# A four-stage image transformer on one core: normalisations spread over earlier stages, expert products as column halves, and batched routing

## The chip, the cores and the metric

The kernel runs on one core of a Trainium2 chip. The metric is device time of one execution in microseconds (us), lower is better; the kernel before takes 742.8 us (median of 3 runs).

## The reference

128 images of 96 x 96 become 64 tokens of 64 features each; four residual blocks follow. All of it is fp32.

```python
h = tok(x)            # two Haar wavelet levels, 7 maps resized to 8 x 8, maps @ W + b
h = h + relu(flat(sigmoid((n @ Wq) (n @ Wk)^T * 8) (n @ Wv)) @ Wo)       # n = layernorm(h), 8 heads, per image
# mixture of 8 experts, top 2 by softmax of the two best logits
xn = layernorm(h) * gamma + beta
w  = scatter(softmax(top_k(xn @ Wr + br, 2)))
h  = h + sum_e w[..., e] * (gelu(xn @ W1[e] + b1[e]) @ W2[e] + b2[e])     # 64 -> 128 -> 64
h  = h + relu(batchnorm(softmax(q k^T / 64) v @ Wl + bl)) + n             # n = layernorm(h), one head
h  = h + dense_mixture(layernorm(h))  # 8 experts of three layers, gate from the mean over the images
```

## The kernel before

`h` stays on the chip as [128 partitions, 64 tiles, 64 features]: a tile is 128 tokens (two images). Every stage goes through 16 chunks of 4 tiles (512 tokens). Nothing is scheduled by a tool: for each engine the program is one list of instructions in the written order, and engines meet only at semaphores. Six PSUM banks form a ring (`plan_ring` fixes the order in which products take them and whether ACT or DVE empties them), bank 6 takes transposes, bank 7 small sums. Wide products run as two fp16 passes over a weight that is split in a high and a low part (`two_pass`, `whi` and `wlo`), with the activations normalised, split in two fp16 halves (`xcat`) and transposed (`turn16`); all products with fp32 operands go through `fmm` (L1428), which the profile names for both kinds.

**Tokens.** Eight groups of 16 images. `load_images` (L475, SP's queue) brings one image row per descriptor, 384 bytes; PE resizes rows (`tok_rows`, 4 products, K = 96), turns them (L1509) and sums over the columns (`tok_out`, 4 products of 96 x 128 x 512). DVE adds the bias (L1071), SP stores the tokens to DRAM and loads them back as `h`. Between the groups, at g = 1 to 6, run six parts of the preparation of the attention's weights; in one of them POOL takes a maximum over the partitions (L542) that scales the fp16 splits.

**A layer norm** goes statistics (DVE L1086, L1090), inverse root (POOL L566, L538, and for the mixture's norms a second, refined one, L571 to L579), scale (DVE L1102, ACT L887 in the last stage), fp16 high part (ACT L703), low part (POOL L584), transpose (PE L1542), copy out (ACT L703). Buffers are two deep, so that norm n waits for norm n-1 or n-2. Norms run two (attention) or three chunks ahead of their use.

**Attention**, per chunk on PE: q (8 products of 128 x 128 x 512), turn16 of the next chunk, v (32), turn32 (the fp32 transpose that feeds the scores, L1553), scores (32), av (64 products at N = 64). Keys are folded into q and the output projection into v by the preparation. ACT applies the sigmoid (L748). The second maximum over partitions is in chunk 0.

**Mixture of experts**, per chunk on PE: four rounds of two up products (each two fp16 passes, N = 512) of the next chunk and 8 down products of one tile of this chunk, in which the gelu output (128 hidden x 128 tokens) is the stationary operand and `w2[e]` (N = 64) moves; b2 enters by a product of the turned router weights with a block matrix (L1648, L1428 `b2blk`). DVE weighs each bank by the router weights (L1214), POOL adds the eight experts in a tree (L612, L615, L618, L622). The router's 18 steps on 128 x 32 elements stand between them on DVE.

**Softmax attention** runs the norms of its later chunks inside its own bodies; **the rest** (batch norm, the dense mixture's norms, the dense mixture) follows.

Of the kernel before, what the change touches and what calls it, by code (L numbers as in the profile page):

```python
# [19 lines left out]
F32 = mybir.dt.float32  # L20
F16 = mybir.dt.float16
# [18 lines left out]
NMAPS = 7  # L40
GROUP = 16
# [29 lines left out]
LN_STEPS = (2, 7, 2, 2)  # L71
RT_TANH = 13
RT_STEPS = 18
# [23 lines left out]
def has(ck, n, tail=2):  # L97

    assert not ck.looped or n <= tail and n >= -2
    return ck.looped or 0 <= ck.c + n < CHUNKS  # L100
# [79 lines left out]
def plan_ring(ring):  # L180
    for c in range(CHUNKS):
        ring.plan("att", c, ATT_Q + ATT_V + ATT_S)
# [26 lines left out]
def vit_tower(nc, x, tok_W, tok_b, a_Wq, a_Wk, a_Wv, a_Wo, f_gamma, f_beta, f_Wr, f_br, f_W1, f_b1, f_W2, f_b2,  # L209
# [3 lines left out]
    with ExitStack() as ctx:  # L213
# [35 lines left out]
        wtok = sb("wtok", [R, NMAPS, D])  # L249
        tokb_b = sb("tokb_b", [P, D])  # L250
        colmaps = sb("colmaps", [R, 4, 8, D])
        colmap_part = sb("colmap_part", [R, 3, 8, D])
# [3 lines left out]
        wo_a = sb("wo_a", [P, HEADS, D])  # L256
# [8 lines left out]
        b2blk = sb("b2blk", [CT * E, CT * D])  # L265
        rows = sb("rows", [48, P])
        cols = sb("cols", [P, 48])
# [15 lines left out]
        u2raw = sb("u2raw", [P, 4, D])  # L283
# [4 lines left out]
        s1wide = sb("s1wide", [P, 4, P])  # L288
        s2wide = sb("s2wide", [P, 4, D])
# [10 lines left out]
        img = stage[0:R, :].rearrange("r (g b c) -> r g b c", g=4, b=GROUP)  # L300
        zbuf = sb("zbuf", [R, 2, 4, P])
        ybuf = late[:, 2048:2048 + 4 * R]
# [3 lines left out]
        st = sb("st", [P, CT, 6])  # L306
        mv = sb("mv", [P, 2, CT, 2])
        rstd = sb("rstd", [P, 5, CT])
        xn = sb("xn", [P, CT, 2, D])
        xcat = sb("xcat", [P, CT, 2 * D], F16)  # L310
        x16 = sb("x16", [P, 2, CN], F16)
        x32 = sb("x32", [P, 2, CN])
# [5 lines left out]
        lg = sb("lg", [P, 10, CT, E])  # L318
        top = sb("top", [P, 8, CT])
        iota = sb("iota", [P, CT, E])  # L320
        wtT = sb("wtT", [CT * E, P])
        prod = late.rearrange("p (u t e d) -> p u t e d", u=2, t=CT, e=E)

        qk = sb("qk", [P, 2, 2, 256])
        vv = sb("vv", [P, 2, 256])
        sc = sb("sc", [P, 256])
        pr = sb("pr", [P, 2, 256])
# [8 lines left out]
        zs = x32.rearrange("p u n -> p (u n)")[:, 0:CN]  # L336
        shift = sb("shift", [P, 2, CT])
# [1594 lines left out]
```

## Time and profile before

| | us |
|---|---|
| median of 3 runs (748.95, 742.8, 736.81) | 742.8 |
| the profiled execution | 744.03 |
| its span in the trace | 742.2 |
| tokens, 0 to 91.87 | 91.9 |
| attention, 91.87 to 267.86 | 176.0 |
| mixture of experts, 267.86 to 468.03 | 200.2 |
| softmax attention, 468.03 to 556.66 | 88.6 |
| batch norm, dense norms, dense mixture, to the end | 185.5 |

The stages are cut where PE starts the first product of the next. The span is what the hardware profiler saw of the one profiled execution; 1.8 us lie outside it. In a row of busy time, the share of a window is an average over everything in it. The granted clock (PEclk) is 1 at TensorE's full 2.4 GHz and 0.5 at 1.2.

### The profile page before, as it was taken

What the parts mean: (1) busy time and instruction counts of PE and PEld (TensorE: products, weight loads), DVE (VectorE), ACT (ScalarE), POOL (GpSimd) and SP (SyncE); (2) the same over time, 40 slices, a digit from 0 to 9 for tenths busy, and PEclk for the clock granted to TensorE, in tenths of its full rate; (3) what the DMA queues carried; (4) which work ended last, traced back from release to release, by engine and by line L of the source; (5) the groups of instructions that cost most, each with busy time, mean ns of one, the idle gap of its engine ahead of it and who ended that gap; (6) DMA issues with size and microseconds to landing.
All of it is one profiled execution on the core that took longest, in us unless ns stands there. A gap on an engine that the chain in (4) does not pass through costs nothing.

```text
span 742.2 us, 15543 instructions
## 1 busy us (share of the span) xinstructions
PE 602.5 (81%) x5863; PEld 401.1 (54%) x5863; DVE 481.4 (65%) x1553; ACT 340.6 (46%) x621; POOL 313.6 (42%) x462
## 2 busy tenths in 40 slices
PE   2699695999999879999999999677771345899997
PEld 0254463666666648777777778565550234433332
DVE  3135375655555847787877888798958775466654
ACT  1011062565555565555554554344423576544452
POOL 8000112222222445776767576766632786230000
PEclk9969787999999989999999999867755555799999
DMA  9664200000000000000000000000000000000101
GB/s 174 131 142 100 72 2 1 2 2 3 1 3 2 2 1 1 3 1 1 1 1 1 2 1 1 2 2 1 3 2 0 0 1 1 1 22 21 24 21 29
DMA packets 34961, 14.53 MB, mean 20 GB/s; under 512 B 31996, under 2 KB 33336, under 8 KB 34888
## 3 DMA queue, kind: packets, MB, share of 16 engines
q1 hardware_dynamic: 34024, 12.84, 8.4%
q0 software_dynamic: 864, 0.71, 0.5%
q8 instruction: 47, 0.77, 0.4%
q14 instruction: 26, 0.21, 0.1%
HBM read 9.35 MB, written 4.19 MB: 18 GB/s over the span
## 4 chain that ended last, share of the span: by engine, by line
PE 46%; DVE 19%; issue 16%; POOL 13%; ACT 3%; DMA 2%; SPq 1%; POOLq 0%; DVEq 0%; ACTq 0%
PE bank L1428 41%; POOL rstd L538 6%; DVE xn L1102 5%; DVE st L1086 3%; DVE late L1214 2%; DVE mv L1090 2%; DMA stage<-in_x_dram 2%; POOL xcat L584 1%; PE bank L1542 1%; DVE lg L1181 1%; POOL rstd L566 1%; ACT arena L748 1%; PE bank L1855 1%; SPq L497 1%; DVE lg L1195 1%
## 5 line engine op out<-in xcount | busy, mean ns | idle before, releaser
L1428 PEld LDWEIGHTS bank<-w,arena 128*128 128x128 f32 x1024 | 124.4, 194 | 6.8 <-issue 0.3
L1428 PE MATMUL bank<-w,arena 128*128 128x64 f32 x1024 | 123.6, 275 | 0.0
L793 ACT ACTIVATE arena<-bank,b1c,wscale 128x512 f32<-128x512 f32 x128 | 92.3, 775 | 44.5 <-PE bank L1428 44.3
L1428 PE MATMUL bank<-x,whi 128*128 128x512 f16 (+1 forms) x256 | 86.6, 385 | 4.7 <-ACT arena L793 4.7
L538 POOL TENSOR_TENSOR rstd<-rstd,minus_half 128x4 f32<-128x4 f32 x80 | 84.6, 1057 | 6.3
L1428 PE MATMUL bank<-x,wlo 128*128 128x512 f16 (+1 forms) x256 | 86.4, 383 | 0.0
L1110 DVE COPY arena<-bank 128x512 f32<-128x512 f32 x80 | 53.6, 689 | 47.5 <-PE bank L1428 45.5
L1102 DVE TENSOR_SCALAR xn<-h,mv,rstd 128x64 f32<-128x64 f32 (+1 forms) x192 | 68.4, 418 | 22.7 <-POOL rstd L538 18.4
L1542 PE MATMUL bank<-ident,xcat 128*128 128x128 f16 x256 | 30.3, 254 | 63.6 <-POOL xcat L584 63.6
L703 ACT ACTIVATE x<-bank 128x512 f16<-128x512 f16 (+1 forms) x64 | 38.2, 597 | 93.6 <-PE bank L1428 49.3
L1214 DVE TENSOR_TENSOR late<-bank,lg 128x512 f32<-128x512 f32 x64 | 44.0, 687 | 34.0 <-PE bank L1428 34.0
L1542 PEld LDWEIGHTS bank<-ident,xcat 128*128 128x128 f16 x256 | 19.2, 111 | 83.9 <-issue 55.8
L584 POOL TENSOR_TENSOR xcat<-xn,xcat 128x256 f16<-128x256 f32 x64 | 42.8, 669 | 46.6 <-ACT xcat L703 46.6
L566 POOL TENSOR_TENSOR rstd<-mv,ln_eps 128x4 f32<-128x4 f32 x64 | 14.2, 223 | 98.0 <-DVE mv L1090 91.2
L703 ACT ACTIVATE xcat<-xn 128x256 f16<-128x256 f32 x64 | 26.8, 419 | 60.1 <-DVE xn L1102 59.6
L748 ACT ACTIVATE arena<-bank,sig_scale 128x512 f32<-128x512 f32 x64 | 38.8, 689 | 21.5 <-PE bank L1428 21.3
L1428 PE MATMUL bank<-arena 128*64 128x64 f32 (+1 forms) x1040 | 40.8, 226 | 9.5 <-ACT arena L748 9.3
L591 POOL TENSOR_TENSOR h<-h,resid 128x256 f32<-128x256 f32 x16 | 11.9, 744 | 85.1 <-ACT resid L767 85.1
L1428 PEld LDWEIGHTS bank<-arena 128*64 128x64 f32 (+1 forms) x1040 | 36.4, 139 | 18.9 <-issue 16.9
L1402 DVE SCALAR_TENSOR_TENSOR stage<-bank,neg_t,gwb 128x512 f32<-128x512 f32 x64 | 43.6, 744 | 3.3 <-PE bank L1428 1.3
L1428 PE MATMUL bank<-whi,x 128*64 128x256 f16 (+2 forms) x448 | 44.4, 252 | 1.1 <-ACT x L703 1.1
L1428 PE MATMUL bank<-wlo,x 128*64 128x256 f16 (+2 forms) x448 | 43.6, 249 | 0.0
(230 smaller groups left out, 1188.9 us busy)
## 6 DMA issues: line engine op xcount, KB each, us to landing
stage<-in_x_dram SPq DMA_DIRECT2D x8, 576.0 KB, 6.8
tokens<-late SPq DMA_DIRECT2D x8, 256.0 KB, 2.2
h<-tokens SPq DMA_DIRECT2D x8, 256.0 KB, 3.1
out_dram<-h SPq DMA_DIRECT2D x16, 128.0 KB, 2.0
arena<-in_L_ffn_W_dram SPq DMA_DIRECT2D x2, 256.0 KB
w<-in_L_ffn_W_dram POOLq DMA_DIRECT2D x1, 256.0 KB, 6.8
wo_a<-in_L_attn_Wo_dram SPq DMA_DIRECT2D x2, 128.0 KB, 8.3
arena<-in_L_ffn_W_dram SPq DMA_DIRECT2D x2, 128.0 KB
```

The costliest lines, as they stand in the source:

```text
L538: return nc.gpsimd.tensor_tensor(dst, src, minus_half_like(src), ALU.pow)
L584: nc.gpsimd.tensor_tensor(xcat[:, :, D:2 * D], xn[:, :, ck.u if stage else 0, :], xcat[:, :, 0:D], ALU.subtract).then_inc(n_split, 1)
L703: return nc.scalar.activation(dst, src, ACT.Copy)
L748: nc.scalar.activation(dst, bank_of(ck, "att", name)[:, :], func, scale=sig_scale[:, 0:1]).then_inc(act_emptied, 1)
L793: nc.scalar.activation(gbuf[:, ck.u, e, :], bank_of(ck, "up", f"e{e}")[:, :], ACT.Gelu, bias=b1c[:, e:e + 1], scale=scale_of(wscale, "W1") ...
L1086: v.bn_stats(st[:, t, :], src).then_inc(ln_stats, 1)
L1102: last = v.tensor_scalar(dst, src if stage else bc(src, [P, 2, D]), mv[:, ck.u, t, 0:1], rstd[:, ck.u, t:t + 1], ALU.subtract, ALU.mult)
L1110: v.tensor_copy(dst, bank_of(ck, "att", name)[:, :]).then_inc(dve_emptied, 1)
L1214: v.tensor_tensor(prod[:, ck.u, t], bank_of(ck, "down", f"t{t}")[:, :].rearrange("p (e d) -> p e d", e=E), bc(lg[:, 8 + ck.u, t, :].unsque ...
L1402: v.scalar_tensor_tensor(out=h2w[:, ck.u, k, :].rearrange("p (b f) -> p b f", f=S), in0=bank_of(ck, "two", f"p{k}")[:, :].rearrange("p (b ...
L1428: return mm(out, lhsT, rhs, start=start, stop=stop)
L1542: last = nc.tensor.transpose(d[:, P * t:P * t + P], xcat[:, t, :], ident16[:, :])
```

## The change

**Images.** Two image rows per descriptor (768 bytes); the even and the odd rows of 8 images lie on 48 partitions, those of the other 8 on partitions 64 to 111, by two transfers. `tok_rows` is now 16 products (K = 48, N = 192): for each half the even rows and then the odd ones are accumulated, and the second half waits for the first (`half_done`).

**Norms.** Buffers are four deep. Norms 0 to 11 of the first attention are computed in the token stage, two per group from g = 2, and norms 0 to 7 are turned there, at g = 4 to 7; the others run two per chunk at the start of the attention. The mixture's norms run in the attention, those of the softmax attention in the mixture. The scale of the first two kinds of norm moves from DVE to ACT, for which POOL computes two more small steps (mean times root, and its negative). All transposed activations keep places of their own (`x16all`, `x32all`).

**Experts.** Per chunk: four up products, one pair of pairs of down products, four up products, the other. A down product has `w2[e]` (128 x 64) stationary and 512 tokens moving, and two experts share a bank, one on each half of its partitions. DVE adds b2 and multiplies with the router weights in one instruction per bank; POOL adds the four banks (3 x 128 x 512); PE sums the two halves and turns the result back to token order (`moe_fold`), and DVE adds it to `h`. The router's steps run once for four chunks (17 steps on 128 x 128); its weights are turned, stored to DRAM and loaded back spread over 64 partitions each, by eight transfers of 128 KB per chunk on SP's queue.

**Softmax attention** keeps three bodies with norms. The dense stages keep their order.

```diff
+def norms_at(t):
+    if t < 0:
+        return [2 * t + 12, 2 * t + 13] if t >= -6 else []
+    if t < 2:
+        return [12 + 2 * t, 13 + 2 * t]
+    if t < CHUNKS:
+        return [CHUNKS + t - 2]
...
+def scales_at(t):
+    return norms_at(t - 1)
+def turns_at(t):
+    return norms_at(t - 2)
...
         for c in range(CHUNKS):
-        for t in range(CT):
+        for half in (0, 1):
             if c + 1 < CHUNKS:
-                ring.plan("up", c + 1, [(f"e{e}", "A") for e in (2 * t, 2 * t + 1)])
-            ring.plan("down", c, [(f"t{t}", "V")])
+                ring.plan("up", c + 1, [(f"e{4 * half + e}", "A") for e in range(4)])
+            ring.plan("down", c, [(f"k{2 * half + k}", "V") for k in (0, 1)])
...
             def load_images(g):
-                sp.dma_start(img[:, g % 4], x[g * GROUP:(g + 1) * GROUP, 0].rearrange("b r c -> r b c")
-                             ).then_inc(s_img[g % 4], 16)
+                n = GROUP // 2
+                for half in (0, 1):
+                    sp.dma_start(img[64 * half:64 * half + R // 2, g % 4],
+                                 x[g * GROUP + n * half:g * GROUP + n * half + n, 0].rearrange("b (r s) c -> r b s c", s=2)
+                                 ).then_inc(s_img[g % 4], 16)
...
+            def spread_weights(c):
+                for k in range(PAIRS):
+                    if c >= 2:
+                        ring.wait_emptied(sp, Chunk(c - 2, c % 2, c - 2, False), "down", f"k{k}")
+                    for e2 in (0, 1):
+                        sp.dma_start(bw[64 * e2:64 * e2 + 64, c % 2, k, :], wT_dram[c, 2 * k + e2].partition_broadcast(D)
+                                     ).then_inc(bw_loaded[c % 2][k], 16)
...
+            for g in range(GROUPS):
+                if g == PREP_AT[1]:
+                    pool.wait_ge(prep_dve, PRODUCTS_MAX)
+                    max_over_partitions(0, 2)
+                if g == PREP_AT[3]:
+                    pool.wait_ge(prep_dve, EPS_ADDED)
+                    inverse_root(s12[:, :, :], s12[:, :, :]).then_inc(prep_pool, 1)
+                norms(g - GROUPS)
...
             def moe_body(ck):
+                expert_sum(ck, 1)
+                expert_sum(ck, 2)
+                for n in norms_at(ck.c + CHUNKS):
+                    roots_of(n)
+                for n in scales_at(ck.c + CHUNKS):
+                    low_part(n)
+                    if n >= 2 * CHUNKS:
+                        add_x(n)
+                expert_sum(ck, 3)
...
+            def moe_down(ck, k):
+                ring.wait_free(pe, ck, "down", f"k{k}")
+                for e2 in (0, 1):
+                    last = fmm(bank_of(ck, "down", f"k{k}")[64 * e2:64 * e2 + 64, :], w2[:, 2 * k + e2, :],
+                               gbuf[:, ck.u, 2 * k + e2, :])
+                last.then_inc(ring_full, 1)
+
+            def moe_fold(ck):
+                pe.wait_ge(tree_step, ck.c * 3 + 3)
...
                 for t in range(CT):
+                    last = fmm(bank[7][:, 256 + D * t:256 + D * t + D], prod[:, ck.u, 0, P * t:P * t + P], fold)
+                last.then_inc(folded, 1)
...
+                for half in (0, 1):
                     if more:
+                        for e in range(4):
+                            moe_up(nx, 4 * half + e)
+                    if half == 0:
                         ring.wait_emptied(pe, ck, "up", f"e{E - 1}")
+                    elif has(ck, -1):
+                        moe_fold(later(ck, -1))
+                    moe_down(ck, 2 * half)
+                    moe_down(ck, 2 * half + 1)
+                    (route_and_turn, turn_second)[half](ck.c + CHUNKS, turns_at(ck.c + CHUNKS))
```

**Order on PE, one body of the mixture.** Before (first half of a body; `w` is W2, `arena` the gelu output, `x` the turned activations):

```order
L1648 MATMUL bank<-consts,lg 32x128
L1428 MATMUL bank<-x,whi 128x512
L1428 MATMUL bank<-x,wlo 128x512
L1428 MATMUL bank<-x,whi 128x512
L1428 MATMUL bank<-x,wlo 128x512
L1542 MATMUL bank<-ident,xcat 128x128 x4
L1428 MATMUL bank<-w,arena 128x64 x8
L1428 MATMUL bank<-b2blk,wtT 128x256
```

After (the second half of one body and the first of the next, from the fold of the chunk before on):

```order
L1514 MATMUL bank<-consts,late 128x64 x4
L1514 MATMUL bank<-arena,w 64x512 x4
L1514 MATMUL bank<-x16all,whi 128x512
L1514 MATMUL bank<-x16all,wlo 128x512
...
L1514 MATMUL bank<-arena,w 64x512 x4
L1514 MATMUL bank<-whi,x16all 128x8
L1514 MATMUL bank<-wlo,x16all 128x8
```

What was eight products of 128 x 64 four times a body is now four of 64 x 512 twice; between the two stand four up products (eight passes) in one piece, and four products for the fold.

**Order on POOL, one body of the mixture.** Before:

```order
L566 TENSOR_TENSOR rstd<-mv,ln_eps 128x4
L538 TENSOR_TENSOR rstd<-rstd,minus_half 128x4
L571 TENSOR_TENSOR rstd<-rstd,mv 128x4
L573 TENSOR_TENSOR rstd<-rstd 128x4
L575 TENSOR_TENSOR rstd<-rstd,ln_eps 128x4
L538 TENSOR_TENSOR rstd<-rstd,minus_half 128x4
L579 TENSOR_TENSOR rstd<-rstd 128x4
L612 TENSOR_TENSOR late<-late 128x4x256
L615 TENSOR_TENSOR late<-late 128x4x128
L618 TENSOR_TENSOR late<-late 128x4x64
L622 TENSOR_TENSOR h<-h,late 128x256
L584 TENSOR_TENSOR xcat<-xn,xcat 128x4x64
```

After:

```order
L708 TENSOR_TENSOR late<-late 128x512 x3
L649 TENSOR_TENSOR rstd<-mv,ln_eps 128x4
L626 TENSOR_TENSOR rstd<-rstd,minus_half 128x4
L672 TENSOR_TENSOR xcat<-xn,xcat 128x4x64
L713 TENSOR_TENSOR h<-h,xn 128x256
```

The row of three adds is the last add of one body and the first two of the next; the root between the second and the third add belongs to a norm of the softmax attention, and has two steps where the mixture's had seven.

**Order on PE in the token stage, group 4.** Before:

```order
L1509 MATMUL bank<-consts,late 96x128 x4
L1428 MATMUL bank<-stage,consts 32x384 x4
L1428 MATMUL bank<-colmaps,zbuf 128x512 x4
L1471 MATMUL bank<-consts,wv1raw 64x64
L1472 MATMUL bank<-consts,rows 128x48
```

After:

```order
L1601 MATMUL bank<-consts,late 96x128 x4
L1514 MATMUL bank<-stage,resize 32x192 x16
L1622 MATMUL bank<-ident,xcat 128x128 x4
L1629 MATMUL bank<-consts,xn 128x128 x4
L1514 MATMUL bank<-late,zbuf 128x512 x4
L1622 MATMUL bank<-ident,xcat 128x128 x4
L1629 MATMUL bank<-consts,xn 128x128 x4
L1557 MATMUL bank<-consts,wv1raw 64x64
L1558 MATMUL bank<-consts,rows 128x52
```

The transposes of two norms stand ahead of and behind the group's `tok_out`; PE waits in order at each of them for the norm's whole chain.

## Rows read from the trace of the kernel before

**Rows 1.** Busy time by stage: window; its us, PE, PEld, DVE, ACT, POOL; PEclk, DMA, GB/s.

```profile
0.00:91.87 91.87, 65.55 (x260) 31.89 (x261) 31.58 (x81) 10.97 (x19) 20.93 (x49) 0.86 0.62 125
91.87:267.86 175.99, 148.45 (x2325) 102.86 (x2324) 109.03 (x338) 93.77 (x167) 49.88 (x84) 0.96 0.01 2
267.86:468.03 200.17, 191.45 (x1500) 156.01 (x1500) 157.25 (x562) 106.50 (x175) 132.71 (x174) 0.98 0.01 1
468.03:556.66 88.63, 64.44 (x987) 49.88 (x986) 70.77 (x273) 36.42 (x76) 50.78 (x75) 0.70 0.01 2
556.66:742.20 185.54, 132.58 (x793) 60.43 (x793) 112.75 (x301) 92.96 (x185) 59.28 (x81) 0.78 0.05 12
```

**Rows 2.** Same view: one attention chunk, one mixture chunk, four softmax chunks, the start.

```profile
162.30:172.01 9.71, 8.86 (x148) 6.24 (x145) 5.88 (x18) 5.59 (x10) 2.58 (x4) 1.00 0.01 2
297.78:310.15 12.37, 11.85 (x98) 9.68 (x96) 9.89 (x38) 6.67 (x11) 8.95 (x12) 1.00 0.00 1
485.99:507.43 21.44, 16.37 (x267) 13.08 (x269) 18.93 (x76) 9.84 (x21) 13.09 (x21) 0.74 0.01 2
0.00:20.00 20.00, 5.12 (x24) 1.72 (x24) 7.15 (x11) 3.45 (x5) 15.81 (x42) 1.00 0.99 174
```

**Rows 3.** Timeline, PE, mixture: start, us, line, operation, tiles, count, idle before and releaser.

```profile
302.89 0.38 PE L1428 MATMUL bank<-x,whi 128*128 128x512 f16 x1
...
303.75 1.89 PE L1428 MATMUL bank<-w,arena 128*128 128x64 f32 x16
305.48 0.38 PE L1428 MATMUL bank<-x,whi 128*128 128x512 f16 x1
```

**Rows 4.** Timeline, PE, dense mixture: four products of 128 x 64 by 512.

```profile
655.08 1.94 PE L1428 MATMUL bank<-stage,uo 128*64 128x512 f32 x8
```

**Rows 5.** Groups by line and shape, whole span: busy us, mean ns; idle before.

```profile
L793 ACT ACTIVATE arena<-bank,b1c,wscale 128x512 f32<-128x512 f32 x128 | 92.3, 775 | 44.5 <-PE bank L1428 44.3
L538 POOL TENSOR_TENSOR rstd<-rstd,minus_half 128x4 f32<-128x4 f32 x80 | 84.6, 1057 | 6.3
L1102 DVE TENSOR_SCALAR xn<-h,mv,rstd 128x64 f32<-128x64 f32 x128 | 50.6, 457 | 10.5 <-POOL rstd L538 6.2 <-POOL rstd L579 3.6
L1402 DVE SCALAR_TENSOR_TENSOR stage<-bank,neg_t,gwb 128x512 f32<-128x512 f32 x64 | 43.6, 744 | 3.3 <-PE bank L1428 1.3
L1086 DVE BATCH_NORM_STATS2 st<-h 128x6 f32<-128x64 f32 x256 | 37.9, 207 | 0.1
L887 ACT ACTIVATE xn<-h,shift,rstd 128x64 f32<-128x64 f32 x64 | 22.9, 429 | 20.5 <-DVE shift L1355 20.5
L615 POOL TENSOR_TENSOR late<-late 128x512 f32<-128x512 f32 x16 | 20.7, 1292 | 1.3
```

**Rows 6.** Timeline, PE, attention: first chunks, one steady chunk, the way out.

```profile
123.88 0.58 PE L1542 MATMUL bank<-ident,xcat 128*128 128x128 f16 x4 [8.71 <-POOL xcat L584]
166.64 0.66 PE L1553 MATMUL bank<-consts,xn 128*128 128x128 f32 x4
169.77 2.31 PE L1428 MATMUL bank<-arena 128*64 128x64 f32 x64 [0.58 <-ACT arena L748]
267.86 0.61 PE L1428 MATMUL bank<-x,whi 128*128 128x512 f16 x1 [4.70 <-ACT arena L793]
```

**Rows 7.** Timeline, POOL: the maxima over partitions and what follows the second.

```profile
54.89 0.38 POOL L542 PARTITION_ALL_REDUCE wmax<-wmax  x1 [38.23 <-DVE wmax L978]
111.55 0.40 POOL L542 PARTITION_ALL_REDUCE wmax<-wmax  x1 [5.97 <-issue]
118.75 0.19 POOL L566 TENSOR_TENSOR rstd<-mv,ln_eps 128x4 f32<-128x4 f32 x1 [6.80 <-issue]
```

**Rows 8.** Timeline, PE, tokens: third group's resize, last group's columns.

```profile
22.40 1.51 PE L1428 MATMUL bank<-stage,consts 96*32 96x384 f32 x8 [6.49 <-DMA stage<-in_x_dram]
78.66 5.40 PE L1428 MATMUL bank<-colmaps,zbuf 96*128 96x512 f32 x8
```

**Rows 9.** DMA issues: tiles, queue, count, KB each, median us to landing.

```profile
out_dram<-h SPq DMA_DIRECT2D x16, 128.0 KB, 2.0
```

More of the change, by code:

```diff
@@ L588, in attention_body @@
             def attention_body(ck):
-                roots_of(ck.c + 2, ck.u, 0 if has(ck, 2) else 1)
+                norms(ck.c)
                 pool.wait_ge(av_relu, ck.c + 1)
@@ L845, in soft_body @@
             def soft_body(ck):
-                if has(ck, 2):
-                    soft_x16(later(ck, 2))
+                for n in turns_at(ck.c + 2 * CHUNKS):
+                    x16_out(n, bank[6])
+                for n in scales_at(ck.c + 2 * CHUNKS):
+                    high_part(n)
                 if has(ck, 1):
@@ L1241, in moe_body @@
+            def moe_body(ck):
+                t = ck.c + CHUNKS
+                weigh(ck, 0)
+                for n in scales_at(t):
+                    if n >= 2 * CHUNKS:
+                        scale(n)
+                for m in routed(t):
+                    router_out(m, t)
+                weigh(ck, 1)
+                if has(ck, -1):
+                    add_experts(later(ck, -1))
+                for n in norms_at(t):
+                    statistics(n)
                 weigh(ck, 2)
-                if more:
-                    router(nx, *range(RT_TANH, RT_STEPS))
+                route(t)
@@ new lines, in route_and_turn @@
+            def route_and_turn(t, ns):
+                wait_if(pe, x32_ready, CHUNKS)
+                pe.wait_ge(x16_ready, ns[0])
+                if routed(t - 1):
+                    pe.wait_ge(rt_logits, routed(t - 1)[-1] + 1)
+                b, part = routing(t - 1)
+                if b is not None and part == 3:
+                    pe.wait_ge(wt_ready, b + 1)
+                for m in routed(t):
+                    router_in(m)
+                turn_weights(t)
+                turn16(ns[0], bank[6])
@@ L1617, in attention_body @@
                 last.then_inc(av_done, 1)
+            def attention_body(ck):
+                turns = turns_at(ck.c)
+                late_x32 = len(turns) == 2
+                att_v(ck)
+                if late_x32:
+                    pe.wait_ge(x32_ready, turns[0])
+                    turn16(turns[0], bank[6])
+                att_scores(ck)
+                if late_x32:
+                    pe.wait_ge(x16_ready, turns[0] + 1)
+                    turn32(turns[0], bank[6])
+                if has(ck, 1):
+                    att_q(later(ck, 1))
+                else:
+                    pe.wait_ge(prep_dve, SPLIT_READY)
+                    for e in range(4):
+                        moe_up(Chunk(0, 0, 0, False), e)
+                if late_x32:
+                    pe.wait_ge(x32_ready, turns[0] + 1)
+                    turn16(turns[1], bank[6])
+                else:
+                    route_and_turn(ck.c, turns)
+                att_av(ck)
+                if late_x32:
+                    pe.wait_ge(x16_ready, turns[1] + 1)
+                    turn32(turns[1], bank[6])
@@ L1760, in soft_body @@
             def soft_body(ck):
-                if has(ck, 2):
-                    soft_turn(later(ck, 2))
+                for n in turns_at(ck.c + 2 * CHUNKS):
+                    turn16(n, bank[6])
                 if has(ck, 1):
```

808 lines of the change are left out of this document (400 added, 408 removed).

## The prediction

> **What bounds the kernel now.** I read the busy time by stage first [rows 1]. PE is busy for 148 of 176 us in the attention and for 191 of 200 us in the mixture: these two stages, half of the span, are PE's, at a granted clock near 1. In the softmax attention PE is busy for 64 of 89 us and DVE for 71: neither fills it. In the token stage nothing is full either.
>
> Then one steady chunk of each stage [rows 2]. Attention: 9.71 us, PE 8.86. Mixture: 12.37 us, PE 11.85, DVE 9.89, POOL 8.95, ACT 6.67. Softmax attention: 21.44 us for four chunks, 5.36 each, with DVE at 4.73, PE at 4.09 and a clock of 0.74. So a mixture chunk pays for each us taken off PE until DVE, at 9.9, or POOL comes next; a softmax chunk pays for what leaves DVE and for waits.
>
> Then the timeline inside those chunks, which gives the price of each group [rows 3, 4, 6], and the groups by shape [rows 5].
>
> **The experts.** Four up passes take 0.86 us (302.89 to 303.75), eight down products 1.73 (303.75 to 305.48) [rows 3]. There are four of each per chunk: 3.46 + 6.92 = 10.4 of PE's 11.85. A down product of the new kind, 128 x 64 stationary and 512 moving, stands in the dense mixture: four in 1.94 us [rows 4]. Eight make 3.88 in place of 6.92. The fold is four products with N = 64, half of a down group: 0.87. One turn16 is 0.29 (0.58 at half clock [rows 6]). PE: 3.46 + 3.88 + 0.87 + 0.29 = 8.5 us a chunk; the products with b2 and the turned weights are gone, the router's are left in the first four chunks only.
>
> What comes next is a loop of hand-offs through POOL, since its program puts the root of a norm between the second and the third add. Third add to third add: fold 0.9 with its hand-off 1.0, add to h at most 0.74 (priced by the 512-wide instruction on a bank [rows 5], with half of the columns; I take 0.5), statistics 1.1 (four at 0.207 [rows 5] and their aggregates), the third weighing 0.74, second add 1.29, root 1.4 (a power is 1.06 [rows 5], with the add ahead of it), low part and add of x 0.7 each (half of the 1.29 for 512 columns), third add 1.29: 8.7, with hand-offs 9.0. ACT has 8 gelus of 0.775 = 6.2 plus two copies, about 7.2. DVE loses three in four of the router's steps (each now four times as wide) and gains nothing large (four weighings of 0.74 instead of four of about the same, four scales of 0.457 as before), so it stays under its 9.89. POOL falls to 3 x 1.29 + 1.4 + 1.4 = 6.7.
>
> So two limits of 8.5 and 9.0 lie close to each other, and they interlock; I take 9.4 a chunk. Bounds: 8.5 if the loop is hidden, 9.9 if DVE keeps all it has today. 16 x 9.4 = 150; four up products ahead of the first body 1.7; in the first body two nine-step roots on POOL, some 8 us, of which I count 4. **Mixture 156 instead of 200.** The 4.7 us for which PE waits on its way in [rows 6] are in the 200 and go with it, since four up products now run in the last attention chunk and the norms and weight splits are ready chunks earlier.
>
> The Trainium skill speaks against the new form: its page "TensorEngine Tiling (Array Packing)", section "Key Properties", says that a change of tiling mode drains TensorE, and the body changes between whole and half arrays four times. If each change cost the 0.17 us by which a pass's duration (0.38) exceeds its spacing (0.86 / 4), that would be 11 us and a time of 702. I leave it out: the row of the dense mixture has such a change at both ends and still shows four products in 1.94.
>
> **Softmax attention.** Its norms move into the mixture for 13 of 16 chunks. DVE loses four scales (4 x 0.457 = 1.8) and the statistics, of 4.73, and is at 2.8; PE loses the turn. Its remaining chunk is 3.7 us at today's clock and some 3.2 at full clock. Bounds: 3.2 (PE alone) and 5.36 (hand-offs, not DVE, set the period). I take 3.9, near PE, since DVE was the longest [rows 2]: 62 + 3 for the last three bodies with norms. **65 instead of 89.**
>
> **Attention.** A chunk keeps v, scores, q, av and one turn16; it loses turn32, 0.66, for 12 of 16 chunks and the wait of 0.58 for the sigmoid ahead of av [rows 6], because next chunk's q now stands there; it gains router products of about 0.4. 9.71 - 0.66 - 0.58 + 0.4 = 8.9. Twelve such chunks: 107. Chunks 0 to 3 still do two norms each: 10 each, 40. The second maximum over partitions stays, in chunk 0: before, POOL needed 5.97 us ahead of it and 6.80 after it, and PE then waited 8.71 [rows 6, 7]; norms four deep do not cover that, for chunk 2 needs a norm that POOL does after it. I keep 9 us. First q 2, half clock after the stall 5. **163 instead of 176.**
>
> **Tokens.** Here the change costs. Resizing doubles PE's columns passed: a group's four products took 1.51 at half clock [rows 8], so 16 take about 3.0 there, 1.5 at full clock; 6 to 12 us over eight groups, some of it inside the 26 us in which PE is idle. Larger descriptors bring images sooner (PE waited 6.49 us for group 2 [rows 8]), which brings the first maximum from 54.9 [rows 7] to about 52.5. But now POOL does that maximum ahead of all norms, pays the 6.80 us after it [rows 7], then two roots (1.8 each with four small steps), ACT scales 8 tiles (8 x 0.429 = 3.4 [rows 5]), high part 0.5, low part 0.7: the first norm can be turned at about 68, and PE waits for it in order at group 4, ahead of `tok_out`. From there: group 4 to 77 (two turns, 5.4 of `tok_out` at half clock [rows 8], copies); group 5 not before 86, because POOL first waits there for the vector preparation and takes a power and two more roots; groups 5 to 7 at 7 (full clock) to 10.5 (half), 27; the small preparation 4 and copies 2. **The first q at 120 instead of 91.9.** Bounds: 92, where PE never waits for a turn, and 128, all at half clock.
>
> **Sum.** 120 + 163 + 156 + 65 + 185.5 (unchanged: its order is the same) = 689.5, and 1.8 outside the span: **691 us**, to be compared with the profiled 744.0, which is 0.2% above the median shown; I do not correct for that.
>
> **The rivals.**
> (a) The turns in the token stage are hidden: POOL's reload overlaps with its wait, and q starts at about 95. 691 - 25 = **666**. Against: POOL stood 38 us waiting for this maximum, and the norms stand behind it. 0.10.
> (b) The mixture's loop is longer than I added up and its period stays near today's 12.37: 691 + 16 x 3.0 = **739**, no change to be seen. For: nine hand-offs between four engines, two in-order queues. Against: each of its terms is a row. 0.10.
> (c) The clock. The mixture runs at 0.98 since PE hardly pauses; the softmax attention, where PE is busy in three quarters of the time, gets 0.70 to 0.74 [rows 1, 2]. If the mixture, at 8.5 of 9.4 busy, falls to 0.78 as in the last stage, a chunk takes 10.9: 691 + 24 = **715**. The page "TensorE: Matmul & The Clock Gate" of the Trainium skill, section "HAM oscillation — how this bites in real kernels", describes it: bursts separated by waits begin each at the lower rate. Against: pauses in the new chunk are short, and the attention with 0.85 us of pauses in 9.71 holds 1.00. 0.14.
> (d) Slower. The spread of the weights: 1 MB a chunk in eight transfers of 128 KB on one queue, which DVE's weighing waits for. A 128 KB store takes 2.0 us [rows 9]; if eight go one after the other, a chunk takes 16: 691 + 14 x 6.6 = **783**. It decides above 1.2 us per transfer (period 9.4), and makes the kernel slower by 2% from 1.8 (period 14.2). Against: at the start the engines move 174 GB/s [rows 2], by which 1 MB takes 6.0, and the transfers run a chunk ahead. 0.05.
> (e) The down pairs take the time of two separate products each (7.8 a chunk): period 12.9, **745**. Against: the dense mixture's rows. 0.03.
> The forecast keeps 0.58.
>
> **Range and chances.** A measurement of this kernel tells about 2% from no change (its three runs lie within 0.8% of their median), so 728 and 758 are the bounds. Faster: forecast, (a), (c): 0.82. Same: (b), (e): 0.13. Slower: (d): 0.05. The likeliest case alone reaches from 675 to 712 by its unknown costs: tokens 113 to 128, mixture 8.9 to 9.9 a chunk, softmax 3.4 to 4.4. With (a) and (c) the range is 662 to 727.
>
> **What would show it.** Token stage: PE idle for some 5 us at the first turn16, released by POOL; first q near 120. Attention: one wait of 8 us or more at a turn16 near chunk 2, later chunks at 8.9. Mixture: groups of four 64 x 512 products in 1.9 us, period 9 to 10, PE busy at 85% or more; DVE's idle time ahead of the weighing released by PE, not by a DMA (else d). Softmax attention: DVE idle, PE first. The forecast fails if the mixture's period is over 11 or if q starts before 100 or after 135.

## The result: 6.0% faster, by the stages not as forecast

The changed kernel takes 695.5 us (median of 4 runs, 693.34 to 696.04) against 745.9 for the kernel before on the same chip (736.81 to 750.67): a ratio of 0.9395, 95% interval 0.9321 to 0.9469. Forecast were 691 us. The profiled execution took 694.9, its span is 693.1.

Busy time by stage of the changed kernel (window; its us; PE, PEld, DVE, ACT, POOL; granted clock, DMA share, GB/s):

```profile
0.00:131.97 131.97, 89.25 (x508) 47.76 (x509) 45.37 (x165) 31.32 (x72) 41.55 (x96) 0.81 0.42 86
131.97:282.64 150.67, 136.41 (x2386) 99.68 (x2386) 96.75 (x298) 116.69 (x249) 79.51 (x177) 0.98 0.06 18
282.64:444.94 162.30, 144.31 (x738) 57.66 (x737) 111.73 (x313) 108.90 (x180) 102.73 (x126) 0.97 0.29 93
444.94:507.60 62.66, 50.52 (x952) 40.30 (x948) 45.93 (x133) 24.72 (x54) 19.57 (x28) 0.80 0.01 2
507.60:693.10 185.50, 132.20 (x793) 59.88 (x793) 112.74 (x301) 92.90 (x185) 59.22 (x81) 0.78 0.05 12
```

| us | before [rows 1] | forecast | measured | off by |
|---|---|---|---|---|
| tokens | 91.9 | 120 | 132.0 | +12 |
| attention | 176.0 | 163 | 150.7 | -12 |
| mixture | 200.2 | 156 | 162.3 | +6 |
| softmax attention | 88.6 | 65 | 62.7 | -2 |
| rest | 185.5 | 185.5 | 185.5 | 0 |

The sum came out right by luck: two errors of 12 us cancel. The token stage lost 40 us; the other three won 89.

**Tokens.** Timeline of PE at the first turns and the first q (start, us, then line, operation and tiles; in brackets the idle time before and its releaser):

```profile
78.33 0.61 PE L1622 MATMUL bank<-ident,xcat 128*128 128x128 f16 x4 [8.46 <-POOL xcat L672]
96.15 0.61 PE L1622 MATMUL bank<-ident,xcat 128*128 128x128 f16 x4 [6.60 <-POOL xcat L672]
107.68 0.61 PE L1622 MATMUL bank<-ident,xcat 128*128 128x128 f16 x4 [2.78 <-POOL xcat L672]
131.97 0.38 PE L1514 MATMUL bank<-x16all,whi 128*128 128x512 f16 x1 [0.98 <-DVE x32all L1194]
```

and of POOL, which releases them:

```profile
61.11 0.37 POOL L630 PARTITION_ALL_REDUCE wmax<-wmax  x1 [46.59 <-DVE wmax L1070]
68.83 0.19 POOL L649 TENSOR_TENSOR rstd<-mv,ln_eps 128x4 f32<-128x4 f32 x1 [7.36 <-issue]
77.60 1.30 POOL L672 TENSOR_TENSOR xcat<-xn,xcat 128x256 f16<-128x256 f32 x2
153.28 0.39 POOL L630 PARTITION_ALL_REDUCE wmax<-wmax  x1 [6.00 <-issue]
161.15 0.19 POOL L649 TENSOR_TENSOR rstd<-mv,ln_eps 128x4 f32<-128x4 f32 x1 [7.47 <-DVE mv L1175]
```

The first maximum over partitions came at 61.1, not 52.5. The roots of norms 0 and 1 stand behind it, and those of 2 and 3 ahead of the first low part: 8.8 us from 68.83 to 77.60. PE waits for each group's first turn in order, with 5 us of column sums behind it.

**Attention.** The wait in chunk 2 stayed, as forecast (9 us). Two steady chunks then take 15.81 us, without any idle time of PE (the wait first, then the window of the two chunks):

```profile
165.56 0.59 PE L1622 MATMUL bank<-ident,xcat 128*128 128x128 f16 x4 [9.38 <-issue]
```

```profile
208.79:224.60 15.81, 15.81 (x298) 11.79 (x296) 8.92 (x28) 13.12 (x29) 9.55 (x23) 1.00 0.01 2
```

**Mixture.** One body with router steps and a later one without, as windows; then the timeline of PE in the latter:

```profile
321.36:331.51 10.15, 9.65 (x66) 4.02 (x64) 8.87 (x25) 7.06 (x13) 6.29 (x7) 1.00 0.35 111
405.63:414.46 8.83, 8.69 (x46) 3.58 (x44) 6.34 (x18) 6.36 (x11) 6.27 (x7) 1.00 0.38 118
```

```profile
405.63 1.00 PE L1514 MATMUL bank<-consts,late 128*128 128x64 f32 x8
406.56 1.94 PE L1514 MATMUL bank<-arena,w 128*64 128x512 f32 x8
408.43 0.39 PE L1514 MATMUL bank<-x16all,whi 128*128 128x512 f16 x1
```

The fold takes 0.93 and four down products 1.87, the prices of the forecast. PE fills 8.69 of 8.83; no loop of hand-offs holds the body. Six bodies with router steps take 9.6 to 10.5. An early body waits once for the two long roots (nine steps each) on POOL:

```profile
307.02 0.61 PE L1622 MATMUL bank<-ident,xcat 128*128 128x128 f16 x4 [5.58 <-POOL xcat L672]
```

The eight transfers of router weights that one chunk needs land 3.0 us after issue (page, DMA issues). They overlap, since eight times 3.0 us would not fit into a body of 8.83:

```profile
stage<-expert_weights SPq DMA_DIRECT2D x128, 128.0 KB, 3.0
```

**Softmax attention.** It splits in two: while norms are left PE waits and the granted clock is 0.58, then it is 0.94.

```profile
444.94:469.20 24.26, 17.43 (x238) 14.04 (x236) 13.44 (x42) 8.12 (x16) 9.40 (x14) 0.58 0.01 1
469.20:507.60 38.40, 33.10 (x718) 26.26 (x716) 32.49 (x92) 16.60 (x38) 10.16 (x14) 0.94 0.01 3
```

### The profile page after: what moved, and what is told of

Its sections match the earlier page's. It is cut to its first block, busy times and chain, and to the rows that moved or that the text cites. A ratio compares the mean times of both kernels' runs of the same rounds, so it can differ in the third digit from the quotient of the medians.

```text
span 693.1 us, 14605 instructions
## 1 busy us (share of the span) xinstructions
PE 552.7 (80%) x5371; PEld 305.3 (44%) x5371; DVE 412.5 (60%) x1209; ACT 374.5 (54%) x737; POOL 302.6 (44%) x506
## 4 chain that ended last, share of the span: by engine, by line
PE 61%; issue 11%; DVE 9%; POOL 9%; ACT 6%; SPq 2%; DMA 2%; DVEq 0%; POOLq 0%; ACTq 0%
PE bank L1514 55%; POOL rstd L626 4%; ACT arena L895 2%; PE bank L1622 2%; DVE st L1172 2%; DMA stage<-in_x_dram 2%; POOL late L708 1%; ACT x16all L787 1%; PE bank L1629 1%; PE bank L1983 1%; DVE mv L1175 1%; PE bank L1861 1%; DVE late L1320 1%; POOL rstd L649 1%; SPq L562 1%
## 5 line engine op out<-in xcount | busy, mean ns | idle before, releaser
L1514 PE MATMUL bank<-x16all,whi 128*128 128x512 f16 (+1 forms) x320 | 109.4, 375 | 5.8 <-ACT arena L895 2.5
L1514 PE MATMUL bank<-x16all,wlo 128*128 128x512 f16 (+1 forms) x320 | 108.5, 371 | 0.0
L895 ACT ACTIVATE arena<-bank,b1c,wscale 128x512 f32<-128x512 f32 x128 | 90.5, 781 | 10.3 <-PE bank L1514 10.2
L708 POOL TENSOR_TENSOR late<-late 128x512 f32<-128x512 f32 x48 | 60.8, 1268 | 53.2 <-DVE late L1320 53.2
L1514 PE MATMUL bank<-arena,w 128*64 128x512 f32 x256 | 64.7, 621 | 4.8 <-DVE late L1320 4.1
L1208 DVE COPY arena<-bank 128x512 f32<-128x512 f32 x80 | 52.5, 686 | 19.8 <-PE bank L1514 19.6
L1320 DVE SCALAR_TENSOR_TENSOR late<-bank,cols,stage 128x512 f32<-128x512 f32 x64 | 46.2, 737 | 25.8 <-issue 13.7
L821 ACT ACTIVATE xn<-h,shift,rstd 128x128 f32<-128x128 f32 (+1 forms) x128 | 48.6, 470 | 9.8 <-POOL shift L667 9.6
L854 ACT ACTIVATE arena<-bank,sig_scale 128x512 f32<-128x512 f32 x64 | 39.0, 687 | 13.7 <-PE bank L1514 13.7
L1488 DVE SCALAR_TENSOR_TENSOR stage<-bank,neg_t,x32all 128x512 f32<-128x512 f32 x64 | 43.6, 744 | 3.8 <-PE bank L1514 1.8
L1514 PE MATMUL bank<-late,zbuf 96*128 96x512 f32 x64 | 44.2, 856 | 0.0
L1163 DVE TENSOR_TENSOR late<-bank,tokb_b 128x512 f32<-128x512 f32 x8 | 5.5, 691 | 61.1 <-PE bank L1514 61.1
L1514 PE MATMUL bank<-whi,x16all 128*64 128x256 f16 (+2 forms) x448 | 40.8, 239 | 0.0
L1514 PE MATMUL bank<-wlo,x16all 128*64 128x256 f16 (+2 forms) x448 | 40.6, 238 | 0.0
```

Source lines behind the costliest of these rows:

```text
L708: nc.gpsimd.tensor_tensor(y[:, 0, :], y[:, 0, :], y[:, k, :], ALU.add).then_inc(tree_step, 1)
L821: last = nc.scalar.activation(dst, src, ACT.Identity, bias=shift[:, n % 4, t:t + 1], scale=rstd[:, n % 4, t:t + 1])
L854: nc.scalar.activation(dst, bank_of(ck, "att", name)[:, :], func, scale=sig_scale[:, 0:1]).then_inc(act_emptied, 1)
L895: nc.scalar.activation(gbuf[:, ck.u, e, :], bank_of(ck, "up", f"e{e}")[:, :], ACT.Gelu, bias=b1c[:, e:e + 1], scale=scale_of(wscale, "W1") ...
L1208: v.tensor_copy(dst, bank_of(ck, "att", name)[:, :]).then_inc(dve_emptied, 1)
L1320: v.scalar_tensor_tensor(out=prod[:, ck.u, k, :], in0=bank_of(ck, "down", f"k{k}")[:, :], scalar=cols[:, 48 + k:49 + k], in1=bw[:, ck.u, k ...
```

## The experiments

Ratios are against the kernel before in the same job, with 95% intervals; the changed kernel's is 0.9395.

**Turns behind the column sums.**

```diff
-                for n in turns_at(g - GROUPS)[0:1]:
-                    turn16(n, bank[4])
-                    turn32(n, bank[5])
                 tok_out(g)
-                for n in turns_at(g - GROUPS)[1:2]:
+                for n in turns_at(g - GROUPS):
                     turn16(n, bank[4])
```

> The changed kernel, with the transposes of both norms of a group behind the group's column sums instead of one ahead and one behind. My theory: PE's waits of 8.5, 6.6 and 2.8 us at groups 4 to 6 cost time because column sums of some 5.2 us stand behind them in order; with the sums first, 5.2 + 5.2 + 2.8 = 13 us are filled, less some 1.3 us between the two turns of a group: 683 to 687 instead of 695, first q near 120. Rival: the end of the stage is set by ACT and POOL (scales and roots of the later norms), PE's waits only move: 692 to 697.

675.2 us, ratio 0.9129 (0.9032 to 0.9226). More is won than expected: the first turn waits 4.2 us instead of 8.5, the later ones under 1, and the first q starts at 113, 19 us sooner. Between the turns of one group there is less to wait for as well (0.4 to 1.0 us a group instead of 1.25), and the granted clock from the first turn to the first q is 0.82 instead of 0.76.

```profile
78.78 0.61 PE L1622 MATMUL bank<-ident,xcat 128*128 128x128 f16 x4 [4.17 <-POOL xcat L672]
113.00 0.38 PE L1514 MATMUL bank<-x16all,whi 128*128 128x512 f16 x1 [0.99 <-DVE x32all L1194]
```

**No maxima over partitions.** In `max_over_partitions`:

```diff
-                nc.gpsimd.partition_all_reduce(wmax[:, 1, a:b], wmax[:, 0, a:b], P, ...ReduceOp.max)
+                nc.gpsimd.tensor_tensor(wmax[:, 1, a:b], wmax[:, 0, a:b], wmax[:, 0, a:b], ALU.add)
```

> The changed kernel with both maxima over the partitions left out (each partition takes its own, doubled, by an ordinary POOL instruction at the same place). My theory: what costs is not the 0.4 us of the maximum but POOL's change to it and back (6.0 before, 7.4 behind): the 9.4 us that PE waits at a transpose in chunk 2 go, and the first norm in the token stage is 7 us earlier, which shrinks the 8.5 us wait of PE at group 4: together 12 to 17, 678 to 683. Rival: the chain of roots, scales and low parts holds PE at both places anyway: 690 or more, and still a wait of over 5 us in chunk 2.

677.6 us, ratio 0.9155 (0.9064 to 0.9247), as expected: the first turn starts at 70.75 without a wait (below), the first q at 122.94, and in chunk 2 no wait over 2.2 us is left. Two instructions of 0.4 us cost 18.

```profile
70.75 0.40 PE L1622 MATMUL bank<-ident,xcat 128*128 128x128 f16 x4
```

**Old image rows.** `load_images` and `tok_rows` as in the kernel before.

> The changed kernel with the old image loading: one row per descriptor, one transfer per group, four resize products of 96 rows. My theory: the new form doubles the columns that PE passes (3.1 us a group at half clock instead of 1.5) and brings no image earlier (first resize at 10.6 instead of 9.6, third at 23.8 instead of 22.4), so the old form brings the first maximum over partitions back from 61 to about 55, and the stage ends 5 to 9 us earlier: 686 to 690. Rival: the larger descriptors make room on the queue for the later groups, and without them the stage is the same or longer: 695 to 702.

689.9 us (686.48 to 691.63), ratio 0.9316 (0.9219 to 0.9412). The intervals overlap with the changed kernel's; the runs do not, and the trace agrees: the maximum comes at 56.65 instead of 61.11, the first q at 126.89 instead of 131.97. The pair at the end of this section settles it. In one point the expectation is wrong: the larger descriptors do bring the second group sooner (its resize starts at 15.26, and at 17.16 after a wait of 2.9 us for the DMA with the old rows), but not the third (23.78 and 24.26).

**Rounds of two.** `plan_ring` and PE's body as four rounds of two up products and one pair of down products:

```diff
-                for half in (0, 1):
-                        for e in range(4):
-                            moe_up(nx, 4 * half + e)
+                for t in range(4):
+                        for e in (0, 1):
+                            moe_up(nx, 2 * t + e)
...
-                    moe_down(ck, 2 * half)
-                    moe_down(ck, 2 * half + 1)
+                    moe_down(ck, t)
```

> The changed kernel with the mixture's body as four rounds of two up products and one pair of down products, instead of two rounds of four and two; the fold ahead of the third pair. PE's work is the same, the array changes its form eight times a body instead of four. My theory: PE's work sets the period of 8.8 and a change of form is hidden, so the stage stays within 5 us of 162, all in all 692 to 700, with some wait for the last gelu at the first pair. Rival (each change of form drains the array, 0.17 us): four more a body, 11 us, 706; rival that the grouping by four is what brought the gain: over 715.

696.0 us, ratio 0.9414 (0.9299 to 0.9529): no difference. Its late bodies take 8.97 (two folds below), 0.14 more than 8.83 for four more changes of the array's form; of the bodies with router steps the first is longer (12.3), the second alike (10.2), the later ones shorter (9.0 to 9.1 instead of 9.6 to 9.9).

```profile
382.96 1.00 PE L1514 MATMUL bank<-consts,late 128*128 128x64 f32 x8
384.90 0.39 PE L1514 MATMUL bank<-x16all,whi 128*128 128x512 f16 x1
385.87 1.08 PE L1514 MATMUL bank<-arena,w 128*64 128x512 f32 x4
386.88 0.39 PE L1514 MATMUL bank<-x16all,whi 128*128 128x512 f16 x1
391.93 1.00 PE L1514 MATMUL bank<-consts,late 128*128 128x64 f32 x8
```

The 0.14 is not the price of the changes, because PE's short gaps in the body of 8.83 are gone here. Four up passes between half-array groups take 0.97 (384.90 to 385.87); in the old kernel, between whole-array products, they took 0.86 [rows 3]. Two down products take 1.01 (385.87 to 386.88), where two without an edge take 0.86 (half of the 1.72 in the next run). By these starts a change costs some 0.13 us, an estimate near the rival's 0.17.

**Down products twice.** In `moe_down`: `for e2 in (0, 1, 0, 1)`.

> The changed kernel with every down product done twice (the second writes the same result again). My theory: PE bounds the mixture's body (8.69 us busy of 8.83), so the 3.74 us of a chunk's down products come on top in full: 16 x 3.7 = 59, about 754; in bodies with router steps somewhat less, so 745 to 755. Rival: a loop of hand-offs or DVE bounds the body and PE has room: 715 to 735.

736.8 us, of 2 runs, ratio 0.9986 (0.982 to 1.0152), 41 us more than the changed kernel: less than expected, more than the rival. Late bodies go from 8.83 to 12.13 (below), +3.3, where PE is full; the first bodies, with router steps, by 1.8 to 2.8, since there PE had been waiting for DVE. A group of eight down products takes 3.59 (412.46 to 416.05), one of four 1.87, so that four more cost 1.72, not 1.87.

```profile
411.53 1.00 PE L1514 MATMUL bank<-consts,late 128*128 128x64 f32 x8
412.46 3.65 PE L1514 MATMUL bank<-arena,w 128*64 128x512 f32 x16
416.05 0.39 PE L1514 MATMUL bank<-x16all,whi 128*128 128x512 f16 x1
423.66 1.00 PE L1514 MATMUL bank<-consts,late 128*128 128x64 f32 x8
```

**Weights spread once.** `spread_weights(c)` for c < 2 only, and DVE waits for those.

> The changed kernel with the router weights spread over the partitions for the first two chunks only (the other chunks take those again, 14 MB less moved; the weights are still turned and stored). My theory: the transfers run ahead of their use and nobody waits for them: 694 to 697. Rival: they delay the weighing or slow other engines' accesses: 685 or less.

695.6 us, ratio 0.9431 (0.9347 to 0.9514): the 14 MB cost nothing.

**Routed once.** `routing(t)` gives only the first batch.

> The changed kernel with the router's steps, the transposition and the storing of its weights for the first four chunks only (the later chunks take the weights of those). My theory: the bodies with router steps take 10.2 us instead of 8.8 because the weighing stands behind the steps on DVE and PE waits for its bank (0.4 to 1 us at a time); without them eight to nine bodies lose 1.3 each: 10 to 12 us, 683 to 686. Rival: these bodies are long for the filling of the pipeline, not for DVE: 693 or more.

691.8 us (690.47 to 694.32), ratio 0.9381 (0.9293 to 0.9469): about 4, not 10 to 12, and by the times alone this is hardly more than their spread. The bodies show where it comes from: they fall to 8.84 as expected (below), but only six were long, by 6.5 us together, not nine by 1.3, and the first two of them stay at 9.6 to 9.7 without router steps.

```profile
329.40 1.00 PE L1512 MATMUL bank<-consts,late 128*128 128x64 f32 x8
338.24 1.00 PE L1512 MATMUL bank<-consts,late 128*128 128x64 f32 x8
```

**The kernel before with half the down products.** In its `moe_down`:

```diff
-                for e in range(E):
-                    last = fmm(bank_of(ck, "down", f"t{t}")[:, D * e:D * e + D], gbuf[:, ck.u, e, P * t:P * t + P], w2[:, e, :])
+                for e in range(0, E, 2):
+                    last = fmm(bank_of(ck, "down", f"t{t}")[:, D * e:D * e + 2 * D], gbuf[:, ck.u, e, P * t:P * t + P],
+                               w2[:, e:e + 2, :].rearrange("p e d -> p (e d)"))
```

> The kernel before with half the down products: of each two experts the hidden activations of the first are multiplied with the output weights of both in one product 128 columns wide, those of the second are left out. It takes 3.5 us a chunk off PE, about what the new form takes off, and leaves the router, the weighing and the sums as they were. My theory: in the old order DVE, busy for 9.89 us of a body of 12.37, and its hand-offs come next, so only 1.5 to 2.5 us a chunk are won, 24 to 40 in all: 703 to 719; the rest of the mixture's gain needed the batched router. Rival: PE alone held the body, and all is won: 16 x 3.5 = 56, about 688. Rival: hand-offs hold it already: 735 or more.

745.6 us, ratio 1.0105 (1.0018 to 1.0192): nothing is won. This refutes the gain that my theory forecast, and the first rival. PE's time does fall by half at that place, and PE then waits up to 4.4 us, mostly 2.5 to 3.8, in a body for the router's last step; the steady bodies last 12.2 to 13.7. DVE is now busy for 11.41 of a body of 12.31 (9.89 of 12.37 before):

```profile
293.95 0.28 PE L1648 MATMUL bank<-consts,lg 128*32 128x128 f32 x1 [3.69 <-DVE lg L1197]
306.26 0.40 PE L1648 MATMUL bank<-consts,lg 128*32 128x128 f32 x1 [3.82 <-DVE lg L1197]
```

```profile
293.95:306.26 12.31, 8.49 (x63) 6.23 (x63) 11.41 (x37) 6.78 (x11) 8.94 (x12) 0.98 0.00 0
```

The body is a loop through PE and DVE: PE turns the router's weights and goes on to the bank that DVE waits for, then DVE goes through a weighing, router steps, the scale, another weighing and the last router steps, for which PE waits. Two steps of DVE's part in the kernel before (first fence) and here (second):

```profile
303.09 0.69 DVE L1214 TENSOR_TENSOR late<-bank,lg 128x512 f32<-128x512 f32 x1 [1.36 <-PE bank L1428]
303.91 0.50 DVE L1181 TENSOR_TENSOR lg<-iota,top 128x32 f32<-128x32 f32 x1
```

```profile
298.79 0.69 DVE L1214 TENSOR_TENSOR late<-bank,lg 128x512 f32<-128x512 f32 x1 [0.45 <-PE bank L1428]
299.61 2.22 DVE L1181 TENSOR_TENSOR lg<-iota,top 128x32 f32<-128x32 f32 x1
```

PE's part of the loop falls from 6.5 us (296.57 to 303.09) to 4.8 (293.95 to 298.79). DVE's part grows from 5.8 (to 308.94) to 7.5 (to 306.26), mostly because the compare L1181 now starts beside POOL's wide add and takes 2.22 instead of 0.50 (last section). Over the stage the granted clock also falls, from 0.98 to 0.87.

**The kernel before without router steps, and without steps and half the down products.** `router` keeps its first and last instruction:

```diff
+                if RT_STEPS - 1 in steps:
+                    dve.wait_ge(rt_step, ck.c * RT_STEPS + 1)
+                    v.tensor_tensor(lg[:, 8 + ck.u], L, L, ALU.add).then_inc(rt_step, RT_STEPS - 1)
```

> The kernel before without the sixteen router steps between the logits and the weights, and without the tanh on ACT (the weights are twice the logits, so the choice of the best two is left out). Theory after the run with half the down products: the old body is held by two chains of nearly the same length, PE's 11.85 us and, on DVE, the router's steps strung between the weighings, about 12.3. Taking away one alone gives only the difference to the other: 0.3 to 0.6 us a chunk, 735 to 741. Rival: DVE's chain is what held it: 725 or less.

733.3 us (10 runs, 722.33 to 737.62), ratio 0.9899 (0.9839 to 0.996): a body of 11.82, which PE fills, instead of 12.37.

```profile
311.56 0.27 PE L1614 MATMUL bank<-consts,lg 128*32 128x128 f32 x1
323.38 0.27 PE L1614 MATMUL bank<-consts,lg 128*32 128x128 f32 x1
```

> The kernel before without the router's steps and with half the down products. By the theory of two chains, taking both away lets a body fall to the next bound, PE 8.4 or DVE some 7 us: 2.8 to 3.5 us a chunk, 690 to 702, though each alone gives under 10. Rival: the tree of sums on POOL or the hand-offs hold the body at 11 or more: 720 or more.

706.2 us, ratio 0.9559 (0.9473 to 0.9644). Bodies take 10.1, with a wait of 1.2 for DVE:

```profile
331.37 0.28 PE L1614 MATMUL bank<-consts,lg 128*32 128x128 f32 x1 [1.23 <-DVE lg L1164]
341.49 0.28 PE L1614 MATMUL bank<-consts,lg 128*32 128x128 f32 x1 [1.22 <-DVE lg L1164]
```

By the ratios the time with one cut alone changes by +1.1% and -1.0%, with both by -4.4%, some 33 us. Two bounds of nearly the same length held the body, PE's own work at 11.82 and the loop through DVE at 12.37. The next bound is at 10.1, not at the 8.4 that I expected. What holds it there I did not take apart in full; on the way lies DVE's scale of four tiles, which takes 3.51 (2.34 in the kernel before), its first part beside POOL's wide add:

```profile
337.23 3.51 DVE L1098 TENSOR_SCALAR xn<-h,mv,rstd 128x64 f32<-128x64 f32 x4
```

```profile
336.71 2.35 POOL L612 TENSOR_TENSOR late<-late 128x1024 f32<-128x1024 f32 x1
```

**Three edits together.** The turns behind, the old image rows, and the maxima by a transpose on PE, a row maximum on DVE and a product with ones:

```diff
+                nc.tensor.transpose(bank[7][0:b - a, at:at + P], wmax[:, 0, a:b], ident).then_inc(mx_turned, 1)
...
+                link(v.tensor_reduce(mrow[0:n, :], bank[7][0:n, at:at + P], AX.X, ALU.max))
+                v.tensor_scalar(mdiag[0:n, 0:n], ident[0:n, 0:n], mrow[0:n, 0:1], None, ALU.mult).then_inc(mx_diag, 1)
...
+                fmm(bank[7][:, at:at + b - a], ones[0:b - a, :], mdiag[0:b - a, 0:b - a]).then_inc(mx_spread, 1)
...
+                v.tensor_copy(wmax[:, 1, a:b], bank[7][:, at:at + b - a]).then_inc(mx_taken, 1)
```

> The changed kernel with three edits: the transposes of the token stage behind the column sums, the old image rows, and both maxima over the partitions by PE and DVE (a transpose, a maximum along the row, a product with ones) in place of POOL's instruction. From 675 with the first edit alone: the wait of 9.0 us in chunk 2 goes (-9), the image rows give 5, and the 4.2 us wait at the first transpose goes with POOL's change back: 655 to 663. Rival: PE now waits in order for DVE's row maximum at both places and gives the gain back: 668 or more.

661.5 us (661.09 to 662.46), ratio 0.8957 (0.8881 to 0.9033): the best here, with nothing left out. The first turn comes at 67.44, the first q at 105.23:

```profile
67.44 0.39 PE L1635 MATMUL bank<-ident,xcat 128*128 128x128 f16 x4
105.23 0.38 PE L1520 MATMUL bank<-x16all,whi 128*128 128x512 f16 x1 [1.02 <-DVE x32all L1192]
```

> As the kernel with the three edits, but with two image rows per descriptor as in the change. If the price of that form is PE's doubled passes ahead of the first maximum (4 to 6 us where it was undone alone), it is smaller here, since no norm waits for the maximum any more, but PE's passes remain: 2 to 6 us above the kernel with the three edits, 659 to 667. Rival: the price was only the later maximum: no difference.

667.2 us (665.76 to 669.53), ratio 0.9036 (0.8952 to 0.912): in the same job, 5.7 us above the kernel that differs in the image form alone, and the runs of the two do not overlap. The new form of the images, its transfers and its resize products together, costs some 5.6 us in both settings.

## Why the prediction was right or wrong

**Tokens, 120 against 132: right in kind, short by 12, and outside the stage's own bound of 128.** Two terms of the sum were mis-sized. The first is the maximum, 61.1 instead of 52.5. I took it 2.4 us earlier than before, since larger descriptors would bring images sooner; the third resize, whose wait I counted on, does not come sooner (23.78; 24.26 with the old rows in the changed kernel; 22.40 before [rows 8]). With the old rows the maximum comes at 56.65, so 4.5 us are the price of the new form, whose resize takes 3.1 us a group at the slower pace, as forecast, and 1.8 at the faster (1.5 forecast). The last 1.8 us stand in the changed kernel with the old rows as well, where the first resize starts at 11.05 (9.57 before); why, no run shows. The second term is the roots of norms 2 and 3, which I let run beside ACT's scales: POOL's order puts them ahead of the first low part, some 1.2 us. So the first turn comes at 78.3 instead of 68. "PE never waits for a turn" (rival a) is out. One reading needs a word: the granted clock reads 1.00 in the stretch of [rows 8] that I called half clock, and the old resize takes 1.50 where it reads 0.50 (52.80 to 54.30) and 0.85 where it reads 1.00 (60.83), so the pace there is known by the duration alone.

**Attention, 163 against 150.7: a chunk at 7.9, not 8.9.** Chunks 0 to 3 took 54 with the stall, nearly as summed (40 + 9 + 2 + 5), though the slower pace after the stall cost about 1.3 (scores 3.08 instead of 1.96), not 5. The steady chunk lost every pause: I took turn32 and the sigmoid's wait off, then left the 0.26 wait in, added 0.4 for router products, which take 0.2 (216.18 to 216.38), and nothing for av, which takes 2.08 instead of 2.31 [rows 6]. Twelve such chunks, 97 instead of 107, are most of the error. The range gave this stage no span at all.

**Mixture, 156 against 162.3: the forecast's size holds, two of its reasons do not.** The steady body is PE's (8.69 of 8.83; 8.5 forecast), the loop of 9.0 was hidden, and the 9.4 that I took between them was 0.6 too long. What made up for it is the lead-in, 7.6 us for eight up products that wait for ACT's gelus (282.64 to 290.28) where I had 1.7 for four, an early body's wait of 5.6 for the long roots, where I counted 4, and the router steps on DVE, which lengthen six bodies by 6.5 us.

What failed is also the first step, "a mixture chunk pays for each us taken off PE until DVE, at 9.9". PE's short wait in each body, in the timeline of the kernel before, was the mark of a second bound of nearly the same length, the loop through PE and the router's eighteen small steps on DVE:

```profile
308.94 0.28 PE L1648 MATMUL bank<-consts,lg 128*32 128x128 f32 x1 [0.52 <-DVE lg L1197]
```

With half the down products out nothing was won. The 9.89 of busy time [rows 2] hid this twice over: it does not show that DVE's steps and PE's products stand in series, and it did not stay at 9.89, since small steps of DVE came to lie beside POOL's add. Shorter down products alone would thus not have given the stage's 38 us; with the router's steps out as well some 33 us were won. How much of the rest of the change (batched steps, adds of 512 columns on POOL, roots of two steps) is in the 38, no run here separates.

**Softmax attention, 65 against 62.7: near by its mean alone.** The mean of 3.9 is made of three bodies of 6.7 to 6.9 with norms, at a low clock, one of 4.0, eleven at 2.67 (such as 482.50 to 485.17) and a way out of 9.1. The lower bound that I gave, PE at full clock with 3.2, was still too high: 3.7 at a granted clock of 0.74 is 2.7 at 1.00. DVE's remainder was added up wrong as well: 4.73 less 1.8 for scales and 0.83 for statistics is 2.1 at most, not 2.8; it is busy for 2.53 of the 2.67.

**The other rivals.** (b) and (e): apart from the early body with that wait none is near 12.4, and four products take 1.87 ((e) adds up to 747, not 745). (c): the granted clock in the mixture is 0.97. (d): the transfers overlap, and leaving them out gains nothing. The Trainium skill's "TensorEngine Tiling (Array Packing)", section "Key Properties", says that a change of tiling mode drains TensorE; the trace agrees that a change costs something, some 0.13 us as estimated above. Leaving it out of the sum was right for the reason given: the row of the dense mixture, 1.94 for four products, holds its edges already.

## What to carry to other kernels

Before a stage is costed by its fullest engine, look for a second bound of almost the same length: a short wait in every body, on an engine that is 96% busy, is its mark. Follow that wait back through the engines in series, because cutting the full engine alone may then give little, and here gave nothing. When work is moved into an earlier stage, put each in-order wait behind all work that does not need it; that alone was worth 20 of the 40 us lost here. And an instruction can cost many times its own duration, as the maximum over partitions did on POOL: look at the idle time on both sides of it.

## What the hardware showed

In the changed kernel POOL stands idle 6.0 us ahead of the second maximum over partitions, with the operand ready, and 7.4 behind the first, for 0.4 us of work. The Trainium skill's "GPSIMD Engine Reference", section "Instruction dispatch", gives some 6 us for the first call of freshly loaded code, without an instruction in the profile; the trace agrees for the way in, and shows the way back, which the page does not speak of, as no cheaper. That loading of code fills this idle time is not shown; no run looks inside it.

In the kernel before with half the down products a compare of 128 x 32 elements on DVE took 2.22 us; the same line takes 0.18 a few rows earlier. It began at 299.61, while POOL's wide add ran, and ended with it (the short one and the add):

```profile
297.05 0.18 DVE L1181 TENSOR_TENSOR lg<-iota,top 128x32 f32<-128x32 f32 x1
```

```profile
299.43 2.35 POOL L612 TENSOR_TENSOR late<-late 128x1024 f32<-128x1024 f32 x1
```

This is the rule of the Trainium skill's "SBUF — State Buffer", section "Who interferes with whom": a DVE instruction with two operands in SBUF and a reading one of POOL lock each other out. It is one reason why a chain of small DVE steps beside POOL's adds can be longer than its steps are elsewhere.

The changed kernel shows it too: in four of the six long bodies of its mixture a compare of 128 x 128 elements takes 1.26 or 1.27 us beside an add of POOL (one of them below), and 0.29 elsewhere:

```profile
324.74 1.26 DVE L1244 TENSOR_TENSOR lg<-lg,top 128x128 f32<-128x128 f32 x1
```

```profile
324.59 1.26 POOL L708 TENSOR_TENSOR late<-late 128x512 f32<-128x512 f32 x1 [2.04 <-DVE late L1320]
```
